# Slot tables made one turn behind the placing of the last item, the table of experts two turns behind, and only the ends of the regions at once

### What does this kernel compute?

```python
topk_idx, tw = _route(x, router_w, bias)          # 4 of 16 experts for every token
combine = (one_hot(topk_idx, E) * tw[..., None]).sum(1)
h = einsum('td,edf->etf', x, gate_w)              # every expert: 256 -> 256 -> 256
u = einsum('td,edf->etf', x, up_w)
y = einsum('etf,efd->etd', silu(h) * u, down_w)
routed = einsum('etd,te->td', y, combine)
sh = silu(x @ sh_gate_w) * (x @ sh_up_w) @ sh_down_w   # shared expert, every token
return routed + sh
```

### Which lines change?

The copy of the region ends moves from `slot_tables` into `place`, right behind the placing of item 31. `slot_tables` gets lag 5 in place of 4, and `slot_experts` lag 6 in place of 5; both keep their places in VectorE's list.

```diff
@@ place
                 dve.tensor_copy(to_rows[:, j % 2], choice_row[:]).then_inc(rows_made, 1)
                 at_least(dve, rows_made, item(g, j) * 3 + 3)
+                if isinstance(g, int) and item(g, j) == ITEMS - 1:
+                    dve.tensor_copy(end_rows[:], next_row[:]).then_inc(ends_known, 1)
@@ slot_tables
-                dve.tensor_copy(end_rows[:], next_row[:]).then_inc(ends_known, 1)
                 do(dve.tensor_tensor(counts[:], next_row[:], first_row[:], ALU.subtract))
@@ the list of VectorE
                 (norm_h2, 2), (stats_h1, 0), (choose, 4), (shared_hidden, SHARED_LAG), (h3_made, 3), (place, 4),
-                (slot_tables, 4), (shared_out, SHARED_LAG + 1),
-                (norm_h1, 0), (norm_h3, 3), (v_bias, 2), (h2_made, 1), (gated, 2), (slot_experts, 5)], peel=2)
+                (slot_tables, 5), (shared_out, SHARED_LAG + 1),
+                (norm_h1, 0), (norm_h3, 3), (v_bias, 2), (h2_made, 1), (gated, 2), (slot_experts, 6)], peel=2)
```

### Where does the old version spend its time?

One profiled execution on the slowest core, in us unless ns is written; L12 is line 12 of the kernel. 1 busy time (PEld: TensorE's weight loads), 2 busy tenths in 40 slices (PEclk: granted clock), 3 DMA queues, 4 the chain that ended last, 5 costly groups with the idle time before them and its releaser, 6 DMA issues. The chain is left out here.

```text
span 1455.7 us, 31942 instructions
## 1 busy us (share of the span) xinstructions
PE 1364.5 (94%) x11002; PEld 1194.4 (82%) x11002; DVE 765.0 (53%) x2180; ACT 632.4 (43%) x1311; POOL 679.9 (47%) x902
## 2 busy tenths in 40 slices
PE   7999999994999999999999998989999999999990
PEld 6888888873787788888888887868999999999990
DVE  6778777752246775555555554653333333333330
ACT  1664565552233333333333332312655655655650
POOL 5444444431344765554444443540555555555552
PEclk9999999996999999999999999999999999999995
DMA  8532233204200211111111111263555555555557
GB/s 315 158 131 92 89 101 97 104 15 155 116 16 27 71 60 41 55 48 55 55 48 50 47 40 43 80 231 99 90 101 99 96 100 100 97 99 98 98 88 130
DMA packets 84025, 132.31 MB, mean 91 GB/s; under 512 B 12864, under 2 KB 69056, under 8 KB 82624
## 3 DMA queue, kind: packets, MB, share of 16 engines
q1 hardware_dynamic: 51984, 84.74, 18.0%
q0 software_dynamic: 27312, 41.83, 16.3%
q10 hardware_dynamic: 4608, 4.20, 0.8%
HBM read 77.75 MB, written 57.16 MB: 93 GB/s over the span
## 5 line engine op out<-in xcount | busy, mean ns | idle before, releaser
L1667 PE MATMUL ps<-fc_w 128*128 128x128 f32 x2288 | 278.9, 275 | 0.3 <-ACT fc_w L990 0.3
L1667 PEld LDWEIGHTS ps<-fc_w 128*128 128x128 f32 x2288 | 266.8, 192 | 0.5 <-ACT fc_w L990 0.5
L1392 DVE TENSOR_TENSOR uv_w<-uv_w,ps 128x256 f32<-128x256 f32 x143 | 60.2, 421 | 257.2 <-ACT uv_w L1008 257.2
L850 POOL DMA_INDIRECT out<-o_w,work x72 | 111.9, 1554 | 132.9 <-DVE o_w L1401 129.7
L1000 ACT ACTIVATE fc_w<-expert_gu 128x1024 f32 x143 | 151.2, 1057 | 38.0 <-issue 38.0
L850 POOL DMA_INDIRECT odd_out<-o_w,work x71 | 110.4, 1554 | 94.1 <-DVE o_w L1401 87.8
L832 POOL DMA_INDIRECT rows_dram<-work,to_rows x128 | 127.9, 999 | 51.2 <-issue 51.2
L1684 PE MATMUL ps<-expert_d,uv_w 128*128 x572 | 147.2, 380 | 0.1
L1549 PE MATMUL ps<-work,sh_gu 128*128 128x256 f32 x512 | 118.9, 392 | 6.2 <-DVE work L1220 6.0
L765 POOL TENSOR_TENSOR b_var<-b_mv,eps_col 128x2 f32<-128x2 f32 x48 | 9.6, 201 | 245.0 <-DVE b_mv L1143 244.8
L1549 PE MATMUL ps<-expert_d,fc_w 128*128 128x256 f32 x512 | 117.1, 388 | 2.3 <-ACT expert_d L940 2.3
(11 more groups left out here) (206 smaller groups left out, 2575.1 us busy)
## 6 DMA issues: line engine op xcount, KB each, us to landing
work<-rows_dram SPq DMA_DIRECT2D x143, 144.0 KB, 2.5
expert_gu<-in_x SPq DMA_DIRECT2D x32, 384.0 KB, 3.7
expert_gu<-in_xT SPq DMA_DIRECT2D x32, 384.0 KB, 3.1
h_dram<-work ACTq DMA_DIRECT2D x32, 128.0 KB, 1.7
work<-h_dram SPq DMA_DIRECT2D x32, 128.0 KB, 2.8
out<-work SPq DMA_DIRECT2D x32, 128.0 KB, 2.4
odd_out<-work SPq DMA_DIRECT2D x32, 128.0 KB, 2.4
expert_d<-in_expert_d SPq DMA_DIRECT2D x1, 4096.0 KB, 14.6
```

The lines of the kernel that those rows point to most:

```text
L850: pool.indirect_dma_start(out if j % 2 == 0 else odd_out, bass.IndirectOffsetOnAxis(ap=xg[:, j % XG, ID:ID + 1].bitcast(I32), axis=0), y[: ...
L1392: dve.tensor_tensor(hT[:, j % G].rearrange("p k t -> p (k t)"), act_g[:, j % G, :], ps[:, b, FE:2 * FE], ALU.mult).then_inc(d_read["gu"], 1)
L1667: ins = pe.matmul(ps[:, b, c * P:(c + 1) * P], w_now[:, j % 2, k, c * P:(c + 1) * P], xgT[:, j % G, k, :], start=(k == 0), stop=(k == KD - 1))
```

### How fast was the old version?

| what | value |
|---|---|
| median of 3 runs | 1458.12 us (1458.08 to 1460.86) |
| the profiled execution: its time, its span | 1457.48 us, 1455.7 us |
| mean granted TensorE clock | 0.974 of full speed |
| busy share: PE, PEld, DVE, ACT, POOL | 94%, 82%, 53%, 43%, 47% |
| stage D, gate and up products (L1667) | 2288 matmuls, 278.9 us busy |
| stage B, shared gate and up products (L1549) | 512 matmuls, 118.9 us busy |
| TensorE idle before L1549, released by VectorE's L1220 | 6.0 us in all |

### Did it help?

Change in run time: -0.16%.

| | before | after |
|---|---|---|
| median of 20 runs | 1458.84 us (1457.64 to 1461.00) | 1456.62 us (1455.15 to 1458.41) |
| profiled span | 1455.7 us | 1455.0 us |
| mean granted TensorE clock | 0.974 | 0.972 |
| TensorE idle ahead of the shared gate and up products, released by L1220 | 6.0 us | 4.4 us |

The ratio of the times is 0.9984, with a 95% interval of 0.9977 to 0.9990: 2.3 us less, and between 1.5 and 3.4 us less by the interval. In the changed kernel the lines behind `place` have a number one higher: L1549 is now L1550, L1542 L1543, and the tables' first operation is L1321.

What follows compares the result with a forecast made beforehand. TensorE was taken to bound the kernel: 3.40 us gained at one wait less 1.68 at the next gives 1.72 us, with the clock drop only moving on. Predicted 1456.4 us, range 1454.5 to 1457.9; without the drop 3.41 us, 1454.7.

Steps and rivals of the forecast that it cites:

- The first wait: TensorE's idle after the down product in the turn placing the last item: 4.28 to 0.88 us, next turn 3.40 us earlier.
- The second wait: TensorE's idle one turn later, where the moved tables stand ahead of the bank's copy: 0.88 to 2.56 us, 1.68 us lost.
- the likelier case: The new 2.56 us wait brings the same clock drop one turn later; gain stays 1.72 us, 1456.4 us, about 6 in 10.
- The way to a slower kernel: First block keeps the lower clock, both after it get it too: two further drops of 1.69 us against 1.72, 1459.8 us.
- TensorE loses at one place: In the last turns of stage B, TensorE's only loss is the 4.28 us wait for the bank's copy behind the slot tables.
- What I counted as nothing: The later table of experts, beside another undelayed block of 7.14 us, counted as nothing; earlier region ends only help SyncE.

### Why was the prediction nearly right, and where it missed?

**The main cause.** TensorE bounds this part, and it stood still because VectorE computed the slot tables before it emptied a bank that TensorE needed. With the tables a turn later that wait falls from 4.28 to 0.88 us, a new one grows from 0.88 to 2.66 us a turn on, and the block of 32 matmuls at the lower clock (8.83 in place of 7.14 us) moves on with the wait. Net, TensorE begins the expert stage 1.62 us earlier, counted in both kernels from the start of the gate and up block in the turn that places the last item, and that stage takes it 411.65 us either way. The measured ratio, 0.9984 (0.9977 to 0.9990), is 1.5 to 3.4 us and holds these 1.62 us.

**The first wait: 4.28 to 0.88 us, predicted and measured.** The price came from a later turn of the same trace, where the same copy has nothing ahead of it: TensorE's wait there is the copy and its hand-over alone. The tables could not have saved all 4.28 us, since the copy that empties the bank must follow the down product, and that ended only when the wait began.

**The second wait: predicted 2.56, measured 2.66 us.** This was the mis-sized term. I took the tables' 4.26 us from the old place and set 2.58 us of VectorE's free time against them. In the new place they took 4.47 us, above all because one conversion on 16 columns took 0.42 us where it had taken 0.17. Of these 0.21 us, 0.11 came back: the tables began 0.08 us before the end of VectorE's last product, and the late copy did not need the 0.03 us that it otherwise begins behind the down product. The net gain of the two waits was therefore 1.62 and not 1.72 us.

**The clock: the likelier case came true.** I gave about 6 in 10 to the drop coming back after the new wait. It did: 0.68 of the granted clock in the first 3 us of the block, which is partly at the lower of the two levels (1.2 and 2.4 GHz), and 8.83 us for the block, the same as after 4.28 us of idle. That the wait is the cause was argued in the prediction and is now shown: with 1.89 us of it filled with products that nobody reads, 0.93 us of idle was left, the block began at the same moment, kept a clock of 1.00 and took 7.14 us. The Trainium skill, TensorE: Matmul & The Clock Gate, "What's actually happening", says that the clock is set by how busy the array has recently been; the trace agrees, with 1.00 after 0.93 us of idle and 0.68 after 2.66 us. The way to a slower kernel, that the first block keeps the lower clock and both blocks after it get it too, did not come true: the three blocks took 7.15, 8.83 and 7.14 us.

**One loss was overlooked.** I wrote that TensorE loses at one place. The block before these, in the turn that places the last item, also took 8.84 us, in all six traces. Ahead of it TensorE stood still for 1.48 to 1.74 us and, after 0.66 us of matmuls, for another 0.75. This loss is the same in both kernels, so the sum does not change. But the length of the last wait alone does not decide the clock: 0.75 us stood there ahead of a slow block, and 0.88 us ahead of blocks at full speed.

**What I counted as nothing was next to nothing.** With the table of experts alone a turn later the kernel kept its time (ratio 0.9999, 0.9990 to 1.0009), and the expert stage began 56.46 us after that start, against 56.53. With the ends of the regions late again, the first rows were loaded 6 us later and still came in time; the stage began 0.11 us later.

**The size in the whole time.** 1456.4 us was predicted and 1456.62 measured, but part of that closeness is luck in the starting point: I subtracted 1.72 us from the median of three runs, 1458.12, and over 20 runs that median is 1458.84, from which the same sum gives 1457.1. The medians differ by 2.2 us. The 0.6 us beyond the trace's 1.62 are not explained. No part of the change was found that would give them, and the same program reached this part between 954.8 and 957.8 us in six traces, so single traces can't tell them from scatter.

**What the change left lying.** With the tables in their old turn but behind the copy, all three waits were 0.87 to 0.88 us and no block behind them met the lower clock: the expert stage began 5.09 us earlier than before, and the kernel took 1455.18 us, ratio 0.9972 (0.9960 to 0.9984). That interval overlaps the changed kernel's (0.9977 to 0.9990), so that this kernel is the faster of the two rests on the trace. The tables then delay only VectorE's next product, which has time to spare.

### What carries over to other kernels?

When side work sits ahead of the operation that frees a bank for the bounding engine, first try it behind that operation within the same turn; moving it to a later turn only helps as far as it fits in the free time ahead of the same operation there. Price a wait by its shortest sibling in the trace (here 0.88 us), not by zero. Count the block after each wait too: of the 5.09 us by which the trace shows the expert stage beginning earlier here, 1.69 were the clock after the wait, and 3.40 the wait.

### What did the runs show of the hardware?

- 2.66 us of idle cost TensorE as much clock as 4.28 us: the next 32 matmuls took 8.83 us after either. After a single idle of 0.87 to 0.93 us they took 7.14 or 7.15 us. After two idles of 1.48 to 1.74 and 0.75 us with 0.66 us of matmuls between them, they took 8.84 us.
- Useless products in a wait kept the clock: 1.89 us of them made the block behind them 1.69 us shorter, at no later start. The whole kernel's time, 1457.20 us, did not show the gain.
- A single small VectorE operation of the tables took 0.41 to 0.42 us in place of 0.17 in four of the six traces: the first conversion in the changed kernel and with the new wait filled by useless products, the operation ahead of it with the region ends copied late again, and a copy of 8 columns where the tables stood behind the bank's copy. What delayed it was not tried.
